# Turns two steps later, side work in pieces: an attention and mixture-of-experts kernel

**Profile.** How to read it: one execution, slowest core, us unless ns; L and a number is a source line. 1 busy time by engine, 2 the same in 40 slices (tenths; PEclk the granted TensorE clock), 3 DMA queues, 4 the chain that set the end, 5 groups by cost and what they waited for, 6 DMA issues and landing times.

```text
span 966.8 us, 18515 instructions
## 1 busy us (share of the span) xinstructions
PE 717.7 (74%) x5753; PEld 565.6 (59%) x5753; DVE 687.4 (71%) x1936; ACT 614.2 (64%) x1584; POOL 600.0 (62%) x814
## 2 busy tenths in 40 slices
PE   3577866778777777666887799878887695986852
PEld 1345554556566656444666576757766674885852
DVE  2676887878788878775988788877787884462532
ACT  3697976987888678765887588768675484110000
POOL 4565655965566368886654388668675397244464
PEclk9999887999899879796999799879898798998985
DMA  2373534332233034211453345424553255688831
GB/s 73 82 198 88 143 91 145 111 91 77 61 128 87 17 116 142 67 51 34 132 155 102 83 150 160 123 64 122 168 169 104 69 149 157 202 249 260 262 117 34
DMA packets 86177, 116.83 MB, mean 121 GB/s; under 512 B 10516, under 2 KB 66239, under 8 KB 86079
## 3 DMA queue, kind: packets, MB, share of 16 engines
q1 hardware_dynamic: 81982, 107.26, 37.6%
q0 software_dynamic: 4096, 8.40, 2.8%
HBM read 92.99 MB, written 26.82 MB: 124 GB/s over the span
## 4 chain that ended last, share of the span: by engine, by line
PE 28%; DVE 25%; issue 15%; POOL 14%; ACT 13%; DMA 4%; SPq 1%; POOLq 0%; ACTq 0%; DVEq 0%; PEldq 0%
DVE modt L829 7%; POOL ering L574 7%; DVE nmax L1002 6%; ACT ering L776 5%; PE misc L1076 5%; PE tbank L1063 4%; ACT tring L724 4%; PE upbank L1117 3%; PE misc L1024 3%; PE upbank L1109 3%; POOL og L650 3%; PE sbank L1132 2%; POOL x_scratch L634 2%; DVE mid L979 2%; PE misc L1031 2%
## 5 line engine op out<-in xcount | busy, mean ns | idle before, releaser
L574 POOL TENSOR_TENSOR ering<-ering,rden 128x512 f32<-128x512 f32 (+3 forms) x512 | 356.3, 720 | 248.7 <-DVE rden L817 247.2
L776 ACT ACTIVATE ering<-sbank,nmax 128x512 f32<-128x512 f32 (+3 forms) x512 | 269.7, 531 | 99.7 <-DVE nmax L1002 95.1
L829 DVE SCALAR_TENSOR_TENSOR modt<-tring,ha,tbank 128x512 f32<-128x512 f32 (+1 forms) x384 | 250.1, 651 | 72.7 <-ACT tring L724 71.9
L724 ACT ACTIVATE tring<-tbank,hb,hs 128x512 f32<-128x512 f32 (+1 forms) x384 | 264.1, 714 | 49.1 <-PE tbank L1063 46.4
L1002 DVE TENSOR_REDUCE nmax<-sbank 128x1 f32<-128x512 f32 (+3 forms) x512 | 236.9, 484 | 54.6 <-PE sbank L1134 53.3
L1063 PE MATMUL tbank<-ident,ering 128*128 128x128 f32 x1280 | 223.1, 296 | 58.3 <-POOL ering L574 43.6
L1063 PEld LDWEIGHTS tbank<-ident,ering 128*128 128x128 f32 x1280 | 153.8, 152 | 92.7 <-POOL ering L574 55.2
L1132 PE MATMUL sbank<-kstack,qstack 128*128 128x512 bf16 (+3 forms) x512 | 147.5, 327 | 25.4 <-DMA kstack<-k_scratch 11.4
L776 ACT ACTIVATION_READ_ACCUMULATOR ering<-sbank,nmax 128x1 f32 x512 | 106.7, 208 | 0.0
L1134 PE MATMUL sbank<-causal,identb 128*128 128x128 bf16 x512 | 103.9, 234 | 0.0
L1117 PE MATMUL upbank<-wr,mid 128*128 128x128 f32 x488 | 73.9, 299 | 27.4 <-DVE mid L979 26.9
(11 more groups left out here) (158 smaller groups left out, 851.5 us busy)
## 6 DMA issues: line engine op xcount, KB each, us to landing
wr<-w_scratch SPq DMA_DIRECT2D x99, 578.0 KB, 4.3
qstack<-q_scratch SPq DMA_DIRECT2D x192, 32.0 KB
xg<-x_scratch SPq DMA_DIRECT2D x21, 256.0 KB, 3.1
o_scratch<-osl SPq DMA_DIRECT2D x21, 256.0 KB, 4.7
w_scratch<-L_ffn_W SPq DMA_DIRECT2D x16, 256.0 KB
q_scratch<-qpart SPq DMA_DIRECT2D x24, 128.0 KB, 2.8
k_scratch<-kpart SPq DMA_DIRECT2D x24, 128.0 KB, 2.6
kstack<-k_scratch SPq DMA_DIRECT2D x32, 96.0 KB
```

Of the source, the lines that this page charges most:

```text
L574: g.tensor_tensor(e, e, rden[:, h % ERING, i:i + 1].to_broadcast([P, w]), ALU.mult).then_inc(s_prob, 1)
L724: a.activation(tring[:, n % TRING, 0:w], tbank[:, c, 0:w], ACT.Tanh, bias=hb[:, h % H:h % H + 1], scale=hs[:, h % H:h % H + 1]).then_inc(s ...
L776: a.activation(ering[:, h % ERING, P_OFF[q]:P_OFF[q] + w], sbank[:, Q_BANK[i], Q_COL[i]:Q_COL[i] + w], ACT.Exp, bias=nmax[:, h % ERING, i: ...
L829: v.scalar_tensor_tensor(modt[:, mod_place(h), CHUNK_OFF[c]:CHUNK_OFF[c] + w], tring[:, n % TRING, 0:w], ha[:, h % H:h % H + 1], tbank[:, ...
```

**Old kernel.**

| | us |
|---|---|
| median of 3 runs (lowest, highest) | 968.55 (968.19, 970.38) |
| the profiled execution's own time | 968.59 |
| span of its trace | 966.8 |
| busy PE, DVE, ACT, POOL | 717.7, 687.4, 614.2, 600.0 |
| attention (the last softmax division ends near) | 811 |

**Computes.**

```python
    att = jnp.where(causal[None, None, :, :], att, -jnp.inf)
    probs = jax.nn.softmax(att, axis=-1)
    fire = jax.nn.sigmoid(st * (probs - thr))
    lif_w = fire + lk * (1.0 - fire)
    mod = probs * lif_w
    mod = mod / (jnp.sum(mod, axis=-1, keepdims=True) + 1e-08)
    y = jnp.einsum('bhqk,bhkd->bhqd', mod, v)
...
    h = x @ W_in + b_in
    logits = t @ W_gate + b_gate
    probs = jax.nn.softmax(logits, axis=-1)
    topv, topi = jax.lax.top_k(probs, TOP_K)
    topv = topv / jnp.sum(topv, axis=-1, keepdims=True)
...
    mid = jax.nn.relu(jnp.einsum('nd,edh->neh', t, W1) + b1)
    eout = jnp.einsum('neh,ehd->ned', mid, W2) + b2
    moe_out = jnp.einsum('ne,ned->nd', route, eout)
    out = moe_out.reshape(B, S, -1) @ W_out + b_out
...
    x = _layernorm(x + attention(x))
    x = _layernorm(x + ffn(x))
```

**Patch.** The turns stand two steps further behind their head, and so do the gated weights, the value products and all that follows them. POOL's addition of the value bias is done in four instructions at four steps, and its addition to the residual is moved from step 30 to 48. The layer norms and the routing on DVE are cut into pieces of a few instructions, one a step; the placing first copies the counts from misc into SBUF and releases misc there. The second layer norm's and the sum's steps are spread further where they fall into the attention (the lags under `wide`). The tiles of all sets begin later, so that the scatters, gathers and sums move against the tiles: the fourth set's tiles fill steps 522 to 555 (before, 520 to 553), the fifth's 568 to 582 (before, 555 to 569), the last scatters stand at step 560 (before, 549), and batch 4's sum is at step 558 (before, 551).

```diff
@@ -64,19 +64,20 @@
 SETRING = 3
 
 
-T_LAG, STT_LAG = 7, 9
+T_LAG, STT_LAG = 9, 11
 T_AT = [0, 1, 3]
-PV_LAG, YT_LAG = 25, 27
-YT_TURN, PROJ, LN1_AT, POW1_AT, LN1B_AT, T1T, HROW, HT, GATE, POS = 77, 79, 80, 81, 83, 84, 86, 88, 92, 96
-SLOTS_AT, SCATTER_AT, T1B_AT = 97, 101, 116
+PV_LAG, YT_LAG = 27, 29
+YT_TURN, PROJ, STATS1_AT, POW1_AT, LN1B_AT, T1T, HROW, HT, GATE = 79, 81, 83, 85, 87, 90, 92, 94, 96
+CHOOSE_AT, POS, PLACES_AT = 97, 104, 105
+SLOTS_AT, SCATTER_AT, T1B_AT = 110, 112, 118
 XT, QPROJ, KPROJ, VPROJ, C2_AT = 33, 35, 37, 44, 46
 
 W2S_AT, W_ROWS_AT, W_ROWS_EVERY, CLEAR_AT = 20, 34, 6, (26, 84)
 
 
-MOE_FIRST = [136, 296, 424, 520, 555]
-MOE_EVERY = [8, 5, 4, 1.5, 1]
-SCATTER_EVERY = [4, 4, 4, 2, 0.25]
+MOE_FIRST = [150, 310, 438, 522, 568]
+MOE_EVERY = [8, 5, 3.7, 1.5, 1]
+SCATTER_EVERY = [4, 4, 4, 1.2, 0.25]
...
 Z_AT = {b: GATHER[b] + int(2 * NT * GATHER_EVERY[b]) + 2 for b in range(B)}
-ZT_LAG, OUT_LAG, LN2_LAG, POW2_LAG, LN2B_LAG = 2, 4, 5, 6, 8
+
+SUM_LAG, ZT_LAG, OUT_LAG, STATS2_LAG, POW2_LAG, LN2B_LAG = [
+    [wide if Z_AT[b] < B * STEPS else close for b in range(B)]
+    for wide, close in ((4, 0), (7, 2), (9, 4), (11, 6), (13, 7), (15, 8))]
 SCATTERED_AT = [STEPS * bs[-1] + SCATTER_AT + int(2 * NT * len(bs) * SCATTER_EVERY[g]) for g, bs in enumerate(SETS)]
-END = Z_AT[B - 1] + LN2B_LAG + 2
+END = Z_AT[B - 1] + LN2B_LAG[B - 1] + 3
...
+        counts = sb("counts", [P, 2 * NT + 1, E])
...
-                b = batch_at(s, 8)
-                if b is not None:
-                    pool.wait_ge(s_vst, b + 1)
-                    pool.wait_ge(s_pv, NG * b)
-                    if b == 0:
-                        pool.wait_ge(s_small, SMALL)
-                    for n in range(NT):
-                        ins = g.tensor_tensor(vaug[:, n, :, 0:HD], vst[:, n, :].rearrange("p (h d) -> p h d", d=HD),
-                                              bv[:, :].rearrange("p (h d) -> p h d", d=HD), ALU.add)
-                    ins.then_inc(s_vaug, 1)
+                for n in range(NT):
+                    b = batch_at(s, 14 + n)
+                    if b is not None:
+                        pool.wait_ge(s_vst, b + 1)
+                        pool.wait_ge(s_pv, NG * b)
+                        if b == 0:
+                            pool.wait_ge(s_small, SMALL)
+                        g.tensor_tensor(vaug[:, n, :, 0:HD], vst[:, n, :].rearrange("p (h d) -> p h d", d=HD),
+                                        bv[:, :].rearrange("p (h d) -> p h d", d=HD), ALU.add).then_inc(s_vaug, 1)
                 b = batch_at(s, POW1_AT)
...
-                b = batch_at(s, 30)
+                b = batch_at(s, 48)
                 if b is not None:
...
-                    if s == Z_AT[b]:
-                        t0 = NT * SETS[m].index(b)
-                        pool.wait_ge(s_gat[b % 2], gathered(b))
-                        for j in range(2):
+                    for j in range(2):
+                        if s == Z_AT[b] + j * SUM_LAG[b] // 2:
+                            t0 = NT * SETS[m].index(b)
+                            pool.wait_ge(s_gat[b % 2], gathered(b))
                             g.tensor_tensor(og[:, b % 2, j, :, :], og[:, b % 2, j, :, :],
                                             wts[:, m % SETRING, j, t0:t0 + NT].unsqueeze(2).to_broadcast([P, NT, C]),
                                             ALU.mult).then_inc(s_zw, 1)
+                    if s == Z_AT[b] + SUM_LAG[b]:
                         pool.wait_ge(s_zw, 2 * b + 2)
                         if b:
                             pool.wait_ge(misc_filled, USE["zT", b - 1])
                         g.tensor_tensor(z[:, :, :], og[:, b % 2, 0, :, :], og[:, b % 2, 1, :, :], ALU.add)\
                             .then_inc(s_z, 1)
-                    if s == Z_AT[b] + POW2_LAG:
+                    if s == Z_AT[b] + POW2_LAG[b]:
                         pool.wait_ge(s_var[1], b + 1)
                         g.tensor_tensor(rstd[1][:, :], ve[1][:, :], mhalf[:, :], ALU.pow).then_inc(s_rstd[1], 1)
 
...
-                b = batch_at(s, GATE + 1)
+                b = batch_at(s, CHOOSE_AT + 1)
...
-            def layernorm_stats(which):
...
+            def chained():
+                dve.wait_ge(s_chain, links[0])
+            def chain(ins):
+                links[0] += 1
+                ins.then_inc(s_chain, 1)
+            def layernorm_stats(which, part):
+                if part == 0:
+                    v.memset(ve[which][:, :], 0.0)
+                    for n in range(NT):
+                        ins = v.bn_stats(bn[which][:, n, :], res[which][:, n, :])
+                    chain(ins)
+                if part == 1:
+                    chained()
+                    for n in range(NT):
+                        ins = v.bn_aggr(mv[which][:, n, :], bn[which][:, n, :])
+                    link(ins)
+                    v.tensor_scalar(ve[which][:, :], mv[which][:, :, 1], LN_EPS, None, ALU.add).then_inc(s_var[which], 1)
+            def layernorm_apply(dst, which, b, done, part):
                 dve.wait_ge(s_rstd[which], b + 1)
-                for n in range(NT):
...
+                for n in (2 * part, 2 * part + 1):
+                    v.scalar_tensor_tensor(dst[:, n, :], res[which][:, n, :], mv[which][:, n, 0:1],
+                                           rstd[which][:, n:n + 1].to_broadcast([P, C]), ALU.subtract, ALU.mult)\
+                        .then_inc(done, 1)
 
             def flat(t):
                 return t.rearrange("p n c -> p (n c)")
 
-            def choose_experts(b):
...
+            def choose_experts(b, part):
+                place0 = NT * SETS[SET_OF[b]].index(b)
+                there = slice(place0, place0 + NT)
+                if part == 0:
+                    v.tensor_tensor(lg[:, :, :], misc[:, 0:NT * E].rearrange("p (n e) -> p n e", e=E),
+                                    bg[:, :].unsqueeze(1).to_broadcast([P, NT, E]), ALU.add).then_inc(misc_emptied, 1)
+                    dve.wait_ge(misc_emptied, USE["gate", b])
+                    link(v.tensor_reduce(lmax[:, :], lg[:, :, :], AX.X, ALU.max))
+                    v.tensor_tensor(dlg[:, :, :], lg[:, :, :], lmax[:, :].unsqueeze(2).to_broadcast([P, NT, E]),
+                                    ALU.subtract).then_inc(s_dlg, 1)
+                if part in (1, 2):
+                    for n in (2 * part - 2, 2 * part - 1):
+                        mine = lg[:, n, :].unsqueeze(2).to_broadcast([P, E, E])
+                        other = lg[:, n, :].unsqueeze(1).to_broadcast([P, E, E])
+                        v.tensor_tensor(beat[:, n, :, :], other, mine, ALU.is_gt)
+                        ins = v.tensor_tensor(tie[:, n, :, :], other, mine, ALU.is_equal)
+                    chain(ins)
+                if part == 3:
+                    chained()
+                    link(v.tensor_tensor(tie[:, :, :, :].rearrange("p n a b -> p n (a b)"),
+                                         tie[:, :, :, :].rearrange("p n a b -> p n (a b)"),
+                                         lower[:, :, :].rearrange("p a b -> p (a b)").unsqueeze(1)
+                                         .to_broadcast([P, NT, E * E]), ALU.mult))
+                    chain(v.tensor_tensor(beat[:, :, :, :], beat[:, :, :, :], tie[:, :, :, :], ALU.add))
+                if part == 4:
+                    chained()
+                    link(v.tensor_reduce(rank[:, there, :], beat[:, :, :, :], AX.X, ALU.add))
+                    first = place0 + 2 * NT - NT * len(SETS[SET_OF[b]])
+                    v.tensor_scalar(picked[:, first:first + NT, :], rank[:, there, :], 1.5, None, ALU.is_lt)\
+                        .then_inc(s_picked, 1)
+                if part == 5:
+                    dve.wait_ge(s_elg, b + 1)
+                    link(v.scalar_tensor_tensor(flat(wsel[:, :, :]), flat(rank[:, there, :]), 1.5,
+                                                flat(elg[:, :, :]), ALU.is_lt, ALU.mult))
+                    chain(v.tensor_reduce(wsum[:, :], wsel[:, :, :], AX.X, ALU.add))
+                if part == 6:
+                    chained()
+                    link(v.reciprocal(wrec[:, :], wsum[:, :]))
+                    chain(v.tensor_tensor(route[:, there, :], wsel[:, :, :],
+                                          wrec[:, :].unsqueeze(2).to_broadcast([P, NT, E]), ALU.mult))
+            def give_places(m, part):
 
                 n = NT * len(SETS[m])
-                if m >= SETRING:
...
                 def both(t):
                     return t[:, :, 0:n, :].rearrange("p j n e -> p j (n e)")
 
                 def twice(t):
                     return t.rearrange("p n e -> p (n e)").unsqueeze(1).to_broadcast([P, 2, n * E])
 
-                link(v.tensor_tensor(both(isr), twice(rank[:, 0:n, :]), ranks[:, :].unsqueeze(2).to_broadcast([P, 2, n * E]),
...
+                chained()
+                if part == 0:
+                    if m >= SETRING:
```

(113 more changed lines are left out.)

7 lines of the change are left out of this document (1 added, 6 removed).

**After the run.** Change in run time: +1.5%.

| | before | changed |
|---|---|---|
| median of the runs side by side, us | 968.37 (964.58 to 970.38) | 983.10 (980.14 to 983.98) |
| profiled execution's own time, us | 968.59 | 982.30 |
| span of its trace, us | 966.8 | 980.6 |
| start of the last maximum of the attention, us | 805.1 | 812.2 |
| from there to the end of the span, us | 161.7 | 168.4 |

The changed kernel is slower by a factor of 1.0151 (95% interval 1.0113 to 1.0190). The time forecast, 944 us with a range from 926 to 961, and its direction are both wrong. In the two traces the loss lies in halves: 7.1 us in the attention, up to the start of its last maximum, and 6.7 us in the tail behind it.

What follows compares the result with a forecast made beforehand. From 100 to 800 us no engine alone was taken to set the pace, with in-order waits filling part of the rest; GpSimd decided the tail. 968.5 - 18 (waits) - 8 (tail) + 1.5 (copies, issues) = 944 us, range 926 to 961.

Steps and rivals of the forecast that it cites:

- the waits of PE for the division, the layer norm and the placing would shrink: 100 to 800 us: more steps before the turns, a counts copy and spread pieces act on 33.1, 11.2 and 9.0 us.
- a third of these 53.3 us, 18 us: 100 to 800 us: of PE's three waits 18 us is gained; part of the rest returns as waits for DVE.
- DVE's load as the brake: 100 to 800 us: with DVE 82.6% busy, part of the 53.3 us comes back as waits for DVE.
- The 1.5 us for added copies and issues: Cost of the added copies and more separate issues: a microsecond or two, entered as +1.5 us.
- pieces of a few instructions would help: Attention: pieces spread between the maxima, with two more steps and the counts copy, act on PE's 53.3 us of waits.
- the tail would end 8 us earlier: Tail, where GpSimd decides: reordered tiles and gathers, less the cost of later slots, end it some 8 us earlier net.
- The part on gathers: Tail: gathers of batches 5 and 6 come ahead of most of the last tiles, in time when GpSimd stood idle.
- The term of 5 us for later slots: Tail: the last slots come later by an estimated 5 us, since they follow more tiles.
- The rival in the prediction: Routing in thirteen pieces delays the last scatters, PE idles, GpSimd waits become DVE waits: 975 us; chance of slower 0.10.
- Its 15 us for the scatters: Rival, tail: thirteen routing pieces, one a step, put the last set's scatters some 15 us late, idling PE before last tiles.
- its other half: Rival: the waits for GpSimd only become waits for DVE.

**Why the prediction was wrong.**

**The main cause of the slower time.** The change takes the kernel from 968.4 to 983.1 us (ratio 1.0151). Two more steps are half of a head's four, so a tanh of 512 columns of each head moved into the step in which ACT already makes two exponentials. DVE's reciprocal waits for the first of these, and two gated weights and the next head's first maximum stand behind it in program order. This closes a loop of 4.44 us a head, where a head without side work had taken 4.00 to 4.09. With the two steps alone, in the kernel before, the time rose to 997.83 us (1.0333), the largest loss of any run, though part of it comes from GpSimd's value bias, whose waits grew from 9.6 to 23.0 us. With four steps instead of two in the changed kernel, which puts the tanh back in its old place within the head, the time fell to 969.76 us (1.0061) and the attention ended 17.0 us earlier in the trace. An estimated 9 of these 17 us are the shorter heads without side work; for the rest, place and greater distance were not parted. The place is not the only cost either: with the turns back at 7 steps in the changed kernel the heads are fast again, but PE waits 45.9 us for the division and the time stays at 985.79 us. The second cause is the order in the tail, 6.7 us: with the last batch's routing in one piece and the last tiles ahead of the sums, the kernel with lags of 11 and 13 fell from 969.76 to 962.74 us.

**That the waits of PE for the division, the layer norm and the placing would shrink.** Right: from 100 to 800 us the first fell from 33.1 to 2.3 us, the second from 11.2 to 8.2, and the last, 9.0 us, is gone.

**That a third of these 53.3 us, 18 us, would be gained.** This is the step that failed, with its sign: the attention ended 7.1 us later. The prediction added waits of one engine and forgot what rate the others allow. In a head without side work ACT is busy 3.96 of 4.10 us before the change; behind the first three heads no run has one shorter than 4.0 us at any distance, but a bad place makes it longer. What was seen as slack on PE was in part only the other side of ACT's and DVE's work. In the changed kernel DVE's reciprocals wait 36.2 us for ACT from 100 to 800 us (6.0 before) and PE waits 25.9 us for ACT's exponentials before new scores (5.8 before). The forecast named DVE's load as the brake; it was the order on ACT and DVE. The 1.5 us for added copies and issues was small against what DVE took: its busy time rose by 8.3 us, from 687.4 to 695.7.

**That pieces of a few instructions would help.** In part shown: with the turns at 9 steps in both, the kernel with the side work cut and moved ends its attention at 812.2 us, and the one without at 833.0. Up to 21 us of help, some of it from the value bias alone, whose waits on GpSimd are 23.0 us in the second of them. But with the turns put back at 7 steps the changed kernel still takes 985.79 us, its attention ends at 814.1 and PE waits 45.9 us for the division: the rearranged side work needs the distance. Of the lags that were run only 11 steps, with both distance and place, pay: the attention ends at 795.2, 9.9 us earlier than before.

**That the tail would end 8 us earlier.** Wrong: it is 6.7 us longer. The part on gathers was right: those of batches 5 and 6 are issued by 925.4 us, before the last tile's result at 950.7, and from this result to the end are 29.9 us instead of 34.2. The term of 5 us for later slots was mis-sized. Behind the last maximum the last scatters start after 77.5 us (before 66.1), which is 11.4 us later. They wait for the slots, whose pieces of routing stand one a step between the fourth set's tiles; PE idles 17.2 us for the scattered tokens. But routing in one go does not cure it. With the last batch's routing whole the slots are ready 66.5 instead of 77.3 us behind the last maximum, yet GpSimd first waits 14.4 us for a layer norm's statistics ahead of the scatters and starts them 71.5 us behind the last maximum, PE then waits 8.7 us for the sum of batch 4, and the time is 985.81 us. With the last tiles also put ahead of the sums of batches 5 and 6, the tail is 162.4 us against 161.7 before, and the time 976.94. The tail's loss lies ahead of the last tiles: from the last maximum to PE's turn of the last scattered tokens are 96.4 us in the changed kernel, 82.8 before and 85.6 with both remedies of the tail. The tiles themselves take 42.1 us in the changed kernel and 44.7 before. Whether moving the tiles without the routing would do as much was not run.

**The rival in the prediction** (routing in pieces makes the last scatters late, waits for GpSimd turn into waits for DVE, 975 us) had the direction and half of the mechanism, and was 8 us short; slower had been given a chance of 0.10. Its 15 us for the scatters came out as 11.4 behind the last maximum; its other half named DVE alone where ACT's order was the cause. The chance was too small: a lag measured in steps was changed by an amount that isn't a whole head, and the steps of a head are not alike.

**What to carry to other kernels.**

In a software pipeline whose steps differ within a period, a lag has two sides: its length, which gives slack, and its remainder by the period, which decides what meets on each in-order engine. Lay out the period's work of every engine for the new remainder before adding up waits, and take the rate of a stretch without side work as the floor. Moving work ahead of other work in the tail helps only if no in-order engine has its wait for the moved work in front of the critical one.

**What the runs showed of the hardware.**

Some small instructions on DVE take several times longer in the changed kernel, though their shapes are the same. `place` before (min/median/max in ns), and then in the changed kernel:

```profile
L925 DVE SCALAR_TENSOR_TENSOR place<-tbeg,misc x5: 176/210/211, 157.0 to 869.8; 128x64 f32<-128x64 f32 x3, 128x32 f32<-128x32 f32 x2
```

```profile
L967 DVE SCALAR_TENSOR_TENSOR place<-tbeg,counts x5: 178/1141/1178, 175.9 to 887.5; 128x64 f32<-128x64 f32 x3, 128x32 f32<-128x32 f32 x2
```

One of the long ones, on DVE, and GpSimd at that time:

```profile
362.97 1.18 DVE L967 SCALAR_TENSOR_TENSOR place<-tbeg,counts 128x64 f32<-128x64 f32 x1
```

```profile
362.78 1.29 POOL L571 TENSOR_TENSOR kpart<-k,kpart 128x512 bf16<-128x512 f32 x1
```

DVE's instruction starts 0.19 us after GpSimd's and ends at 364.15, 0.08 us after GpSimd's end. It read one operand from PSUM before and reads both from SBUF now, since the counts are copied there. Of the five `place` in the changed kernel the three long ones (1.14 to 1.18 us) all begin 0.12 to 0.19 us after such an instruction of GpSimd. With lags of 11 and 13 the copy is there as well, but none of the five meets GpSimd, and all take 177 to 217 ns. The same is seen at `wsel`, whose operands were both in SBUF all along: its median is 184 ns before, where seven of the eight meet no instruction of GpSimd and the eighth only the issue of a transfer, and 614 ns in the changed kernel, where the five long ones all begin during an addition of GpSimd. The Trainium skill, "SBUF — State Buffer", section "Terms", says that DVE and GpSimd share a pair of SBUF ports, held as an exclusive lock for a whole instruction, so that the loser blocks fully; by its section "Who interferes with whom" a DVE instruction with two SBUF inputs contends so with a GpSimd instruction that reads SBUF. By that, a DVE instruction with two SBUF inputs that meets a running GpSimd instruction should end shortly after it; the two rows above agree. It looks like a small part of the loss, though no run takes it away alone: DVE's busy time rose from 687.4 to 695.7 us in all, and `wsel` stays long (484 ns) in the kernel with lags of 11 and 13, whose attention is the fastest.
